# Deformable convolution: VectorE blends alone with weights in PSUM, and products are copied tap by tap, held by the count of groups

**Profile.** One profiled execution on the slowest core, in us unless ns is written; L12 is line 12 of the kernel. 1 busy time (PEld: TensorE's weight loads), 2 busy tenths in 40 slices (PEclk: granted clock), 3 DMA queues, 4 the chain that ended last, 5 costly groups with the idle time before them and its releaser, 6 DMA issues. The chain is left out here.

```text
span 1583.4 us, 16993 instructions; the slowest of 8 cores (1566.0 to 1583.4 us)
## 1 busy us (share of the span) xinstructions
PE 1137.9 (72%) x6144; PEld 383.6 (24%) x6144; DVE 1054.7 (67%) x1533; ACT 848.4 (54%) x1510; POOL 1125.9 (71%) x519
## 2 busy tenths in 40 slices
PE   1668999999999999999999998598767640000010
PEld 0343222222222222222222221155333210000000
DVE  4438888888888888888888610313637678666666
ACT  1346677777777777777777897322324332111113
POOL 0030697997997987979979999505854888888882
PEclk9979899999999999999999999798868785555555
DMA  8380000000000000000000000036999998555553
GB/s 242 83 175 1 20 1 11 1 1 11 1 1 11 1 6 5 1 11 1 1 1 1 1 1 1 0 111 179 293 291 283 318 294 263 162 159 163 162 159 113
DMA packets 118914, 140.11 MB, mean 88 GB/s; under 512 B 11732, under 2 KB 97838, under 8 KB 117550
## 3 DMA queue, kind: packets, MB, share of 16 engines
q0 software_dynamic: 23040, 75.52, 16.6%
q1 hardware_dynamic: 94494, 62.98, 14.6%
q10 hardware_dynamic: 1296, 0.53, 0.1%
HBM read 92.55 MB, written 46.45 MB: 88 GB/s over the span
## 5 line engine op out<-in xcount | busy, mean ns | idle before, releaser
L506 DVE TENSOR_REDUCE mx<-ps 128x1 f32<-128x512 f32 x896 | 560.8, 682 | 121.7 <-PE ps L598 118.6
L598 PE MATMUL ps<-kk,queries 96*128 96x512 f16 x896 | 341.3, 385 | 7.5 <-DMA queries<-qk_parts 7.2
L548 PE MATMUL ps<-queries,kk 99*128 99x512 f16 x1024 | 332.0, 382 | 0.4 <-ACT probs L474 0.2
L1054 POOL DMA_INDIRECT wide<-tap_tables,widx x144 | 179.6, 1247 | 113.3 <-DMA tap_tables<-spare 75.0
L474 ACT ACTIVATE probs<-ps,escale 128x512 f32<-128x512 f32 x344 | 213.3, 687 | 87.1 <-PE ps L548 86.6
L474 ACT ACTIVATE wide<-ps,escale 128x512 f32<-128x512 f32 x344 | 217.3, 687 | 77.0 <-PE ps L548 75.9
L474 ACT ACTIVATE spare<-ps,escale 128x512 f32<-128x512 f32 x336 | 207.8, 686 | 47.6 <-PE ps L548 47.3
L448 POOL TENSOR_TENSOR wide<-wide,spare 128x2048 f32<-128x2048 f32 x45 | 204.0, 4534 | 12.9 <-ACT spare L474 8.6
L974 PE MATMUL ps<-wc,kk 128*128 128x128 f32 (+2 forms) x528 | 160.2, 462 | 60.0 <-issue 42.7
L448 POOL TENSOR_TENSOR wide<-wide 128x2048 f32<-128x2048 f32 x40 | 181.5, 4537 | 24.9 <-ACT wide L474 21.3
L1146 PE MATMUL ps<-ident,vsb 128*128 128x128 f32 x32 | 7.8, 416 | 263.7 <-DVE vsb L1193 241.7
(11 more groups left out here) (162 smaller groups left out, 1335.0 us busy)
## 6 DMA issues: line engine op xcount, KB each, us to landing
tap_tables<-spare SPq DMA_DIRECT2D x98, 256.0 KB
tap_tables<-spare SPq DMA_DIRECT2D x66, 192.0 KB
wide<-in_x SPq DMA_DIRECT2D x4, 1024.0 KB, 13.3
x<-in_x SPq DMA_DIRECT2D x2, 2048.0 KB
qk_parts<-spare SPq DMA_DIRECT2D x16, 256.0 KB
queries<-qk_parts SPq DMA_DIRECT2D x24, 128.0 KB, 2.7
wide<-tap_tables,widx POOLq DMA_INDIRECT x144
out<-kk SPq DMA_DIRECT2D x8, 256.0 KB, 2.2
```

Of the source, the lines that this page charges most:

```text
L506: nc.vector.reduce_max(flat[:, m:m + 1], bank, AX.X).then_inc(mx_read, 1)
L548: nc.tensor.matmul(SB[u % len(SB)], kst[0:ROWS, h, jt * P:(jt + 1) * P], qbuf[k % QBUFS][0:ROWS, h, :], start=True, stop=True).then_inc(s_ ...
L598: nc.tensor.matmul(bank, qbuf[c % QBUFS][0:3 * DH, h, t * P:(t + 1) * P], kst[0:3 * DH, h, j * NC:(j + 1) * NC], start=True, stop=True)\
L1054: nc.gpsimd.indirect_dma_start(groups[g % NGROUP][:, u % ST * 4 * P:(u % ST + 1) * 4 * P], None, tables[0:(tap + 1) * ROWS_IN_TABLE, :], b ...
```

**Old kernel.**

| what | us, or as given |
|---|---|
| time, median of 3 runs | 1577.14 (1576.16 to 1579.03) |
| time of the profiled execution / its span | 1585.21 / 1583.4 |
| busy in the span: PE, DVE, ACT, POOL | 1137.9, 1054.7, 848.4, 1125.9 |
| indices ready for the second half; first blend starts | 1101.5; 1101.57 |
| last blend ends; end of span | 1562.97; 1583.4 |
| POOL gathers: x288 in three sets of buffers, mean us of one | 1.25, 1.31, 1.29 |
| ACT scaling of one corner, 128x128 | 0.39 |
| DVE addition of 128x512 (the last of a group) | 0.69 |
| products stored (98 x 256 KB + 66 x 192 KB); gathered | 37.8 MB; 75.5 MB |

**Reference program.**

```python
# layer 0: x = x + softmax attention over 4096 pixels (4 heads of 32)
# layer 1: x = x + deform(_gn(x)), x: (4, 256, 64, 64)
off = conv2d(x, w_off, b_off, 1).reshape(B, 2, 9, H, W)      # 3x3 convolution
py = clip(off[:, 0] + ky + hh, 0, Hp - 1); px = clip(off[:, 1] + kx + ww, 0, Wp - 1)
y0, x0 = floor(py), floor(px); wy, wx = py - y0, px - x0
v = gather(y0, x0) * (1-wy)*(1-wx) + gather(y0, x1) * (1-wy)*wx \
  + gather(y1, x0) * wy*(1-wx)     + gather(y1, x1) * wy*wx      # [B, C, 9, H, W]
y = einsum('bckhw,ock->bohw', v, w) + b
return group_norm(y, gn_w, gn_b)
```

**Modification.** All four corners are now multiplied by VectorE in one instruction (128x2048), with weights that lie in PSUM (`near`, eight taps; the ninth is copied over the first tap's once that is used). One `reduce_sum` over a permuted view adds the four corners, into PSUM (`summed`) from the second tap on, and one addition of 128x512 puts the sum onto `vsb`. ScalarE blends nothing. Products are made in units of four tiles of a single tap (9 units a tap), and ScalarE's copy of a unit waits on the number of groups that VectorE has taken, 14 groups ahead of use; each tap's first gather waits for that tap alone. The two halves of the offsets share two banks, the products and the turned result use banks 4 to 7, and the indices are written ahead of the weights.

```diff
-TAP_GROUPS = ((0, 1), (1, 1), (2, 3), (5, 4))
+UNIT_TILES = 4
+AHEAD = 14
...
-ACT_CORNERS = 1
+WTAPS = 8
...
+        OFFSETS, TURNED_OFFSETS = banks[0], banks[1]
+        summed = ps[:, 0:ST // 4, :].rearrange("p b n -> p (b n)").rearrange("p (t c) -> p t c", t=ST)
+        near = ps[:, 2:4, :].rearrange("p b n -> p (b n)").rearrange("p (q k t) -> p q k t", q=4, k=WTAPS)
...
+            link(nc.vector.tensor_tensor(pos, pos, t1, ALU.subtract))
+            link(nc.vector.tensor_scalar(t2, pos, -1.0, 1.0, ALU.mult, ALU.add))
+            fy, fx = offall[:, part, 0:TAPS], offall[:, part, TAPS:OFFS]
+            far = t2.rearrange("p (t o) -> p t o", o=OFFS)
+            gy, gx = far[:, :, 0:TAPS], far[:, :, TAPS:OFFS]
+            for q, (wy, wx) in enumerate(((gy, gx), (fy, gx), (gy, fx), (fy, fx))):
+                ins = nc.vector.tensor_tensor(wall[:, q, :, part].rearrange("p k t -> p t k"), wy, wx, ALU.mult)
+            link(ins)
+            nc.vector.tensor_copy(near[:, :, :, part], wall[:, :, 0:WTAPS, part]).then_inc(near_ready, 1)
+
...
+        UNITS = [(tap, t, min(UNIT_TILES, PTILES - t)) for tap in range(TAPS) for t in range(0, PTILES, UNIT_TILES)]
         MADE = len(UNITS)
+        A_TAP = MADE // TAPS
...
         def act_products(act, n):
+            tap, _t, m = UNITS[n]
+            held = TILES // ST * (tap * A_TAP + n % A_TAP) // A_TAP - AHEAD * 4 // ST
+            if held > 0:
+                act.wait_ge(taken, held)
             act.wait_ge(z_full, n + 1)
             if n >= STAGES:
                 act.wait_ge(stored[n % STAGES], z_stored(n - STAGES))
-            _k0, ks, _t, m = UNITS[n]
-            nc.scalar.activation(zstage[n % STAGES][:, 0:m * ks * P], ZB[n % len(ZB)][:, 0:m * ks * P],
-                                 ACT.Copy).then_inc(z_sb, 1)
+            nc.scalar.activation(zstage[n % STAGES][:, 0:m * P], ZB[n % len(ZB)][:, 0:m * P], ACT.Copy).then_inc(z_sb, 1)
 
...
-                        if u == 0 or u % TILES == 0 and tap in [k0 for k0, _ in TAP_GROUPS]:
-                            for n in units_of(tap)[-STAGES:]:
+                        if u % TILES == 0:
+                            for n in range((tap + 1) * A_TAP - STAGES, (tap + 1) * A_TAP):
                                 pool.wait_ge(stored[n % STAGES], z_stored(n))
                         if g >= NGROUP and u % ST == 0:
                             pool.wait_ge(taken, g - NGROUP + 1)
...
-                    def scale_group(g):
-                        if g in (0, HALF // ST):
-                            act.wait_ge(points_ready, g // (HALF // ST) + 1)
-                        act.wait_ge(gathered[g % NGROUP], landed(g))
-                        for u in range(g * ST, (g + 1) * ST):
-                            for q in range(ACT_CORNERS):
-                                at = (u % ST * 4 + q) * P
-                                corner = groups[g % NGROUP][:, at:at + P]
-                                ins = nc.scalar.activation(corner, corner, ACT.Copy, scale=weights[:, q, u:u + 1])
-                        ins.then_inc(scaled, 1)
 
...
-                    dve.wait_ge(points_ready, 2)
+                    dve.wait_ge(near_ready, 2)
                     for g in range(GROUPS_IN):
-                        first = g * ST
+                        first, tap = g * ST % TILES, g * ST // TILES
                         four = groups[g % NGROUP].rearrange("p (t q c) -> p t q c", t=ST, q=4)
-                        y = vsb[:, first % TILES:first % TILES + ST, :]
-                        both = pairsum[g % 2][:, :].rearrange("p (t c) -> p t c", t=ST)
-                        w = weights[:, ACT_CORNERS:4, first:first + ST]
+                        y = vsb[:, first:first + ST, :]
+                        w = near[:, :, tap % WTAPS, first:first + ST]
                         each = bass.AP(tensor=w.tensor, offset=w.offset, ap=[w.ap[0], w.ap[2], w.ap[1], [0, P]])
+                        if g == TILES // ST:
+                            nc.vector.tensor_copy(near[:, :, 0, :], wall[:, :, WTAPS, :]).then_inc(last_near, 1)
+                        if g == WTAPS * TILES // ST:
+                            dve.wait_ge(last_near, 1)
                         dve.wait_ge(gathered[g % NGROUP], landed(g))
-                        nc.vector.tensor_tensor(four[:, :, ACT_CORNERS:4, :], four[:, :, ACT_CORNERS:4, :], each,
-                                                ALU.mult).then_inc(weighted, 1)
+                        nc.vector.tensor_tensor(four, four, each, ALU.mult).then_inc(weighted, 1)
                         dve.wait_ge(weighted, g + 1)
-                        dve.wait_ge(scaled, g + 1)
-                        nc.vector.tensor_tensor(four[:, :, 0:2, :], four[:, :, 0:2, :], four[:, :, 2:4, :],
-                                                ALU.add).then_inc(paired, 1)
-                        dve.wait_ge(paired, g + 1)
-                        if first < TILES:
-                            nc.vector.tensor_tensor(y, four[:, :, 0, :], four[:, :, 1, :], ALU.add).then_inc(taken, 1)
+                        corners = four.rearrange("p t q c -> p t c q")
+                        if tap == 0:
+                            nc.vector.reduce_sum(y, corners, AX.X).then_inc(taken, 1)
                         else:
-                            nc.vector.tensor_tensor(both, four[:, :, 0, :], four[:, :, 1, :],
-                                                    ALU.add).then_inc(taken, 1)
+                            if first or tap > 1:
+                                dve.wait_ge(blended, g - TILES // ST)
+                            nc.vector.reduce_sum(summed, corners, AX.X).then_inc(taken, 1)
                             dve.wait_ge(taken, g + 1)
-                            nc.vector.tensor_tensor(y, y, both, ALU.add).then_inc(blended, 1)
+                            nc.vector.tensor_tensor(y, y, summed, ALU.add).then_inc(blended, 1)
```

More of the change, by code:

```diff
@@ L163, in build @@
         indices = widx[:, :, :].rearrange("p k t -> p (k t)")
-        weights = wall[:, :, :, :].rearrange("p q k t -> p q (k t)")
         groups = quarter + [x1[:, 1, i * ST * 4 * P:(i + 1) * ST * 4 * P] for i in range(2)] + pflat[0:2]
-        pairsum = [rsum, an]
         yT = kk[:, 0:2 * N].bitcast(F32)
@@ L214, in build @@
         gathered = [sem(f"gathered{i}") for i in range(NGROUP)]
-        p_added, weighted, paired, taken = (sem(n) for n in ("p_added", "weighted", "paired", "taken"))
-        scaled, blended = sem("scaled"), sem("blended")
+        p_added, weighted, taken, blended = (sem(n) for n in ("p_added", "weighted", "taken", "blended"))
+        near_ready, last_near = sem("near_ready"), sem("last_near")
         y_turned, y_ready = sem("y_turned"), sem("y_ready")
@@ L925, in sample_points @@
             pos = offall[:, part, :].rearrange("p t o -> p (t o)")
-            t0, t1, t2 = (pflat[1][:, (3 * r + i) * n:(3 * r + i + 1) * n] for i in range(3))
+            room = vsb[:, :, :].rearrange("p j c -> p (j c)")
+            t0, t1, t2 = (room[:, (3 * r + i) * n:(3 * r + i + 1) * n] for i in range(3))
             link(nc.vector.tensor_tensor(pos, pos, base[:, part, :].rearrange("p t o -> p (t o)"), ALU.add))
@@ L934, in sample_points @@
             link(nc.vector.tensor_tensor(t1, t1, t2, ALU.subtract))
[L935 to L939, removed]
             low = t1.rearrange("p (t o) -> p t o", o=OFFS)
-            for q, (wy, wx) in enumerate(((gy, gx), (fy, gx), (gy, fx), (fy, fx))):
-                nc.vector.tensor_tensor(wall[:, q, :, part].rearrange("p k t -> p t k"), wy, wx, ALU.mult)
             t0v = t0.rearrange("p (t o) -> p t o", o=OFFS)[:, :, 0:TAPS]
@@ L949, in sample_points @@
                                     ALU.add).then_inc(points_ready, 1)
[L954 to L957, removed]
+            link(nc.vector.tensor_tensor(pos, pos, t1, ALU.subtract))
[8 more added lines that the diff above has]
+        UNITS = [(tap, t, min(UNIT_TILES, PTILES - t)) for tap in range(TAPS) for t in range(0, PTILES, UNIT_TILES)]
         MADE = len(UNITS)
+        A_TAP = MADE // TAPS
         def z_stored(n):
             return 32 * (n // STAGES + 1)
-        def units_of(k0):
-            return [n for n in range(MADE) if UNITS[n][0] == k0]
         def pe_products(pe, n):
@@ L969, in pe_products @@
                 pe.wait_ge(z_sb, n - len(ZB) + 1)
-            k0, ks, t, m = UNITS[n]
+            tap, t, m = UNITS[n]
             for i in range(m):
@@ L973, in pe_products @@
                 for c in range(CC):
-                    ins = nc.tensor.matmul(ZB[n % len(ZB)][:, i * ks * P:(i + 1) * ks * P], h1flat[:, c, e0:e0 + P],
-                                           wc[:, c * TAPS + k0:c * TAPS + k0 + ks, :].rearrange("p k o -> p (k o)"),
-                                           start=c == 0, stop=c == CC - 1)
+                    ins = nc.tensor.matmul(ZB[n % len(ZB)][:, i * P:(i + 1) * P], h1flat[:, c, e0:e0 + P],
```

(50 more changed lines are left out.)

**Predicted.** VectorE was taken to bound the deformable stage: 381 us of blending from 1102 to 1483 instead of 1563, 80 us off, some 10 given back to DMA queueing and tap-turn waits. 1577 - 70 = 1507 us, range 1488 to 1545.

**After the run.** The edit cost 1.1% of the run time.

The changed kernel takes 1599.49 us, median of four runs (1597.77, 1594.10, 1776.78 and 1601.22), and the kernel before 1576.65 us beside it. The ratio is 1.0113, 95% interval 1.0069 to 1.0157: the change made the kernel 1.1% slower. I had forecast 1507 us.

The account below looks back on a forecast made before the run.

Parts of the forecast that it names:

- the 5.37 forecast: Deformable stage: VectorE's us for a group, 2.29 each for product and sum plus 0.69, with gaps; 4.65 in the first tap.
- the 381 forecast: Deformable stage: us of blending, 8 x 4.65 + 64 x 5.37, starting at 1102 and ending at 1483 in place of 1563.
- taking the second SBUF operand away lets every gather run at full pace: GpSimd gathers: each takes 1.22 us with issue, 4.9 a group, instead of 2.45 when started under VectorE's two-SBUF-operand multiplication.
- the multiplication takes 2.29 us and the last addition 0.69: VectorE in blending: 2.29 us for 2048 elements at some 1.04 ns an element, and 0.69 for the last addition.
- the sum takes as long as the multiplication: VectorE's four-corner sum: 2.29 us for 2048 elements, estimated from the earlier multiplication's and addition's durations.
- VectorE then bounds the stage: Deformable stage: VectorE, given more work, sets its length at 5.37 us a group, against 4.9 for the gathers.
- The 10 us given back to the DMA engines and to waits at the turns of taps: Deformable stage: some 10 us lost, as 293 GB/s is about what the full DMA engines moved; gain 70, not 80 us.
- the 75 us of GpSimd's waits for stored products: Gather queue: 75.0 of 113.3 us idle, blamed on copying three or four taps as one group; storing tap by tap removes them.
- blending starts as before: Start of the deformable stage's blending: at 1102 us, unchanged.
- the rest of the kernel keeps its 20.4 us: Behind the blending: the 20.4 us that follow it stay.
- The way to the other side that I named: Gathers still held out by multiplication or sum: about 7 us a group, 504 for 72, ending near 1617; slower given 0.07.

**Why the prediction was wrong.**

The main cause of the slower kernel is the price of one instruction. The sum over the four corners, which lie 512 bytes apart, takes 3.63 us for 2048 elements, where I had 2.29. Over 72 groups (four gathers of 128 points each) that is 72 x 1.34 = 96 us: a group costs VectorE 6.59 us in place of the 5.37 forecast, and the blending takes 475.8 us in place of the 381 forecast. Before the change it took 461.4, and the span of the slowest core grew by 12.6 us. VectorE idles 5.0 us in the blending, so no other engine had a say.

Point by point:

- That taking the second SBUF operand away lets every gather run at full pace was right. The mean of a gather fell from between 1.25 and 1.31 us to 0.95. With the weights put back in SBUF, and the corners added in pairs, gathers took 1.34 us in the mean, those that started under a multiplication 2.42 and 2.74 in the rows read, and the median span of cores 0 to 3 was 1561.6 us, against 1480.1 with the weights in PSUM. The Trainium skill, SBUF — State Buffer, section "Who interferes with whom", says that a VectorE instruction with two SBUF inputs contends with a GpSimd one that reads SBUF, and that one with a single SBUF input, outside its 2-port performance modes, does not; these runs agree.
- That the multiplication takes 2.29 us and the last addition 0.69 was right: 2.28 and 0.69.
- That the sum takes as long as the multiplication was wrong, and this is the step that failed. It carried over a duration per element from rows in which neighbours are read, to a view that steps 512 bytes between elements. With the same instruction over neighbours, 2, 4, 8, 16 or 512 to a sum, it took 2294 or 2295 ns every time, 1.12 ns an element; over elements 512 bytes apart, 4 or 16 to a sum, 3.59 to 3.64 us, 1.75 ns or more an element. So it is the step that costs, and not the number of sums. The Trainium skill, SBUF — State Buffer, section "Door 1: The DMA port swizzle", says that SBUF has 16-byte lines and that each access to a new one pays a penalty. The measured pair agrees in kind; no run here tried a step between 4 and 512 bytes.
- That VectorE then bounds the stage was right, with the larger number. The 10 us given back to the DMA engines and to waits at the turns of taps did not show in the changed kernel, where VectorE waited 5 us. With pair additions VectorE waited 18 to 30 us on cores 0 to 3, more than I had given.
- That the 75 us of GpSimd's waits for stored products go was wrong, though it cost VectorE 5.0 us at the most. They grew to 173 us. The reading behind it was wrong as well: 44.9 of the 75 us stand ahead of the very first gather, and only one wait of 30.0 us, from about 1174 us on, is one for a set of several taps. The changed kernel waits 46.2 us ahead of its first gather, and 126.9 us later, some 15 to 17 us at the turn of each tap. GpSimd needs only 4 x (0.95 + 0.27) = 4.9 us a group and VectorE 6.59, so that most of it is slack.
- That blending starts as before and the rest of the kernel keeps its 20.4 us was right: it starts at 1098.9 us instead of 1101.6, and 1596.0 - 1574.7 = 21.3 us follow it.
- The way to the other side that I named, gathers still held out, did not come about. (Its 504 us of blending in place of 461.4 would also have ended near 1577 + 43 = 1620 us, not 1617.) The kernel got slower in another way, which I had not priced: VectorE itself.

With the corners added in pairs in place of the sum, and all else as changed, cores 0 to 3 ended at 1475 to 1487 us, some 80 us ahead of the same cores of the kernel before (1552 to 1571). That this is close to the gain I had forecast is in part luck: pair additions take 1.93 us where I had 2.29 for the sum, and the waits were longer, so that these cores blended for 367 to 381 us where I had 381 + 10. With the old feed of products on either side, the four-corner sum made these cores 76 us slower than pair additions (1591.1 against 1515.2).

But 1507 us would have been missed with a quick sum too. In all six executions of the kernel with pair additions cores 4 to 7 lagged, and the kernel took 1594 us or more. On the core that ended last in the profiled execution TensorE issued one 128x128 matmul every 2.9 us for long stretches, the products came late, and VectorE waited 124 us for gathers, which accounts for its blending time of 473 us against 367 to 381 on the other die. The forecast has no term for the time in which TensorE makes the products. The changed kernel shows the same stretches on one die, hidden behind VectorE. So two things stood between the change and its gain: the price of the sum, which alone accounts for the time measured, and behind it a late feed on one die. Cores 4 to 7 lagged in all 15 executions of the three kernels here whose cores 0 to 3 ended before 1535 us. Why TensorE is late there stays open.

**What to carry to other kernels.**

Price an instruction from a row with the same access pattern, not only the same count of elements: a view permuted so that the reduced axis steps 512 bytes costs VectorE 1.6 times the time of neighbours, and two additions of contiguous halves (1.23 + 0.70 us) beat one such reduction (3.63 us). Where gathers by GpSimd set the pace, put the second operand of VectorE's long multiplications in PSUM: it was worth 81 us with the pair additions, and nothing behind the slow sum, so look first whether VectorE still has the time for what is moved to it. Read the wait ahead of the first gather apart from those within the stage before counting on a saving. And look at the feed on every core of both dies: the profile of one core does not show that the other die's products come late.

**What the hardware showed that was not expected.**

The same reduction, 2048 elements in, took 2294 ns for 4 sums and for 1024, so that writing more results added nothing. With the step of 512 bytes it took 3.63 us into PSUM and, in the first tap, 3.66 us into SBUF.

TensorE's slow stretches were the other surprise. In the changed kernel's profiled execution cores 0 to 3 each have 213 to 246 us of idle time of this kind ahead of product matmuls, and cores 4 to 7 none. The timeline of core 3:

```profile
1315.88 0.37 PE L974 MATMUL ps<-wc,kk 128*128 128x128 f32 x1 [3.28 <-issue]
1318.78 0.37 PE L974 MATMUL ps<-wc,kk 128*128 128x128 f32 x1 [2.53 <-issue]
1321.67 0.37 PE L974 MATMUL ps<-wc,kk 128*128 128x128 f32 x1 [2.53 <-issue]
```

The granted clock in such stretches is 0.50, but the matmul itself takes 0.37 us there; the 2.5 us between two are idle time. The kernel before has up to 62 us of it on a core of one die, where its products are made early. What sets it off stays open: in a profiled execution it befell the cores of one die and never both dies to this extent, and with weights in SBUF and pair additions it was between 2 and 168 us on the cores of one die. On the die that shows it the blending also starts later, at 1099 to 1102 us against 1079 to 1087 in the changed kernel. As VectorE blends for 469 to 476 us on all eight cores there, this late start is what sets the two dies apart. No run here isolates the cause.
